# Attention and expert block on one core: set-up of the first head pair chunk by chunk, loops unrolled

## What was changed

- The set-up goes chunk by chunk (512 tokens each) instead of kind by kind, and uses all eight PSUM banks, those of scores and sums too.
- The first 20 maxima of head 0, and after them each second one, read q and k directly in pair_qk, where the projection leaves the high parts, and wait only for the chunk's high part; the others still read the copies made by DMA.
- Ahead of the first unit stand 16 maxima; the other 24 of head 0 are spread over steps 0 to 12, and the second head's maxima and the second pair's q and k are set at later steps of the first 36.
- For six of the eight q and k chunks of the first pair the low part is computed by GpSimd from a scaled copy that ScalarE writes to SBUF.
- Head 0's row comes in three parts: 8, 4 and 4 tiles.
- The scaling of the other pairs' weights goes from GpSimd to ScalarE, and two memsets of ops from GpSimd to VectorE.
- ScalarE, GpSimd and SyncE also have each pair's instructions written out; semaphore values are constants.

```diff
+EARLY = sum(t < NT // 2 for t, _ in MAXES)
+SET_UP = EARLY + BATCH
+SETUP_LO_ON_POOL = (("q", 1), ("k", 1), ("q", 2), ("k", 2), ("q", 3), ("k", 3))
+FIRST_DIRECT = 20
+FIRST_MAX_AT = (0, 2, 5, 7, 9, 12)
+FIRST_ROWS_AT = ((6, 8), (15, 12))
+SECOND_MAX_AT = (15, 17, 20, 22, 25, 28, 30, 33, 36, 38)
+SECOND_ROW_AT = (24, 41)
+SECOND_QK_AT = (16, 19, 21, 24, 27, 29, 32, 35)
...
+SETUP_ORDER = [[("x", 0)], [("x", 1)], [("latent", 0)], [("qk", 0, "q", 0)], [("qk", 0, "k", 0)], [("latent", 1)],
+               [max_of(0, 0, i) for i in range(4)], [("x", 2)], [("qk", 0, "q", 1)], [("qk", 0, "k", 1)],
+               [max_of(0, 0, i) for i in range(4, 8)], [("latent", 2)], [("x", 3)], [("qk", 0, "q", 2)],
+               [max_of(0, 0, i) for i in range(8, 12)], [("qk", 0, "k", 2)], [("latent", 3)], [("qk", 0, "q", 3)],
+               [("v", 0, 0, 0)], [("qk", 0, "k", 3)], [("row", 0, 0, 0, NT // 2)],
+               [max_of(0, 0, i) for i in range(12, 16)], [("v", 0, 0, 1)]]
...
-SET_UP = EARLY + BEFORE_ROW + 2 * BATCH
-SETUP_STEPS = number([[("x", g)] for g in range(NCH)] + _half[0] + _half[1]
-                     + [[("v", 0, 0)], [("v", 0, 1)]] + [[w] for w in _first[:EARLY + BEFORE_ROW] + [("row", 0, 0, "first")] + _first[EARLY + BEFORE_ROW:SET_UP]])
...
-            for half in range(2):
-                for w in "qk":
-                    for g in (2 * half, 2 * half + 1):
-                        item = place(SETUP_STEPS, "qk", w, g)
-                        sp.wait_ge(work_free[item.bank], item.turn + 1)
-                cols = slice(half * T // 2, (half + 1) * T // 2)
-                lay_out_for_max(0, for_max[0] if half else for_max_early, k_twin_first, cols)
-                lay_out_for_score(0, for_score[0] if half else for_score_early, cols)
+            wait_hi(sp, "qk", 0, "k", 1)
+            sp.dma_start(k_twin_first[HD:P, half[0]], pair_qk[rows, 2, half[0]]).then_inc(for_max[0], DMA)
+            wait_free(sp, "qk", 0, "q", 0)
+            wait_free(sp, "qk", 0, "k", 0)
+            sp.wait_ge(first_lo, 2)
+            sp.dma_start(ops[0][rows, QA:KA + 1, half[0]], pair_qk[rows, 0:3, half[0]]).then_inc(for_score_early, DMA)
+            sp.dma_start(ops[0][HD:P, QA:KA + 1:2, half[0]], pair_qk[rows, 0:4:3, half[0]]).then_inc(for_score_early, DMA)
+            sp.dma_start(ops[0][rows, KBS, half[0]], pair_qk[rows, 2, half[0]]).then_inc(for_score_early, DMA)
...
+                    if p + h == 0 and (i < FIRST_DIRECT or i % 2 == 0):
+                        wait_hi(pe, "qk", 0, "q", t // TPC)
+                        wait_hi(pe, "qk", 0, "k", g)
+                        r, queries, keys = slice(0, HD), pair_qk[:, 0, :], pair_qk[:, 2, :]
...
+                if kind == "qk" and p == 0 and (which, g) in SETUP_LO_ON_POOL:
+                    nc.scalar.activation(first_scaled[:, SETUP_LO_ON_POOL.index((which, g)), :], src, ACT.Copy, scale=scale) \
+                        .then_inc(work_free[item.bank], 1)
...
-            with act.Fori(0, PAIRS - 1) as p:
-                steps_of(p, BODY_STEPS, LEAD, far)
...
+            for i, (which, g) in enumerate(SETUP_LO_ON_POOL):
+                wait_free(pool, "qk", 0, which, g)
+                at, cols = 0 if which == "q" else 2, slice(g * CH, (g + 1) * CH)
+                nc.gpsimd.tensor_tensor(pair_qk[:, at + 1, cols], first_scaled[:, i, :], pair_qk[:, at, cols], ALU.subtract) \
+                    .then_inc(first_lo, 1)
...
-                nc.gpsimd.tensor_scalar(src, src, WS, None, ALU.mult).then_inc(scaled_w, 1)
```

More of the change, by code:

```diff
@@ L72 @@
 CONSTS = 9
+ROTATING = 4
 WORK_BANKS = 4
+SPLIT = ("x", "latent", "qk", "v", "turn", "experts", "gate")
 DMA = 16
@@ L86 @@
 TURNS = (13, 19, 31, 41)
[L89 to L108, removed]
-            break
[L110 to L114, removed]
-        for half in range(2):
[L116 to L120, removed]
-    else:
[L122 to L126, removed]
@@ new lines, with max_of @@
+SETUP_LO_ON_POOL = (("q", 1), ("k", 1), ("q", 2), ("k", 2), ("q", 3), ("k", 3))
[5 more added lines that the diff above has]
+SECOND_QK_AT = (16, 19, 21, 24, 27, 29, 32, 35)
+ALL = PAIRS * UB
+def max_of(p, h, i):
+    t, g = MAXES[i]
+    return "max", p, h, t, g, i
+STEPS = [[] for _ in range(ALL + LEAD)]
+for _k, _n in enumerate(FIRST_MAX_AT):
+    STEPS[_n] += [max_of(0, 0, i) for i in range(SET_UP + _k * BATCH, SET_UP + (_k + 1) * BATCH)]
@@ new lines @@
+for _n, _t in FIRST_ROWS_AT:
+    STEPS[_n].append(("row", 0, 0, _t, TPC))
+for _p in range(PAIRS):
+    for _phase in range(2):
+        _last = _p == PAIRS - 1
+        if _last and _phase:
+            break
+        _at, _of, _head = _p * UB + _phase * NU, _p + _phase, 1 - _phase
+        _second = _p + _phase == 0
+        for _half in range(2):
+            STEPS[_at + V_AT[_half]].append(("v", _of, _head, _half))
+        for _k in range(len(MAXES) // BATCH):
+            STEPS[_at + (SECOND_MAX_AT[_k] if _second else FIRST_MAX + APART * _k)] += \
+                [max_of(_of, _head, i) for i in range(_k * BATCH, (_k + 1) * BATCH)]
+        for _half in range(2):
+            STEPS[_at + (SECOND_ROW_AT if _second else ROW_AT)[_half]].append(("row", _of, _head, _half * NT // 2, NT // 2))
+    if _last:
+        for _i in range(2 * BLOCKS // TPC):
+            STEPS[_p * UB + NU + 3 + 4 * _i].append(("experts", _i))
+        STEPS[_p * UB + NU + 33].append(("gate",))
+    else:
+        for _i, _n in enumerate(QK_AT if _p else SECOND_QK_AT):
+            STEPS[_p * UB + _n].append(("qk", _p + 1, "qk"[_i // NCH], _i % NCH))
+    for _c, _n in enumerate(TURNS):
+        STEPS[_p * UB + NU + _n].insert(0, ("turn", _p, _c))
@@ new lines, in number @@
+def number(setup, steps):
+    k, s, others, turns, out = 0, 0, 0, [0] * (2 * ROTATING), []
+    rotate = 0
+    maxima = [0] * (2 * ROTATING)
+    for n, row in enumerate(setup + steps):
+        items = []
+        for w in row:
+            if n < len(setup) and w[0] in SPLIT and others >= ROTATING:
+                b = ROTATING + others % ROTATING
+                others += 1
+            elif n < len(setup) and w[0] in SPLIT:
+                b = others
+                others += 1
+            else:
+                b = rotate % ROTATING
+                rotate += 1
@@ L146, in number @@
             if w[0] == "max":
-                maxima[k % WORK_BANKS] = k // WORK_BANKS + 1
-            row.append(Item(k, s, w, k % WORK_BANKS, k // WORK_BANKS, tuple(maxima)))
+                maxima[b] = turns[b] + 1
+            items.append(Item(k, s, w, b, turns[b], tuple(maxima)))
+            turns[b] += 1
             k += 1
             s += w[0] in SPLIT
-        out.append(row)
-    return out
+        out.append(items)
+    return out[:len(setup)], out[len(setup):], turns
 def groups(row):
@@ L158, in groups @@
     for item in row:
-        if item.work[0] == "max" and item.work[4] % BATCH:
+        if item.work[0] == "max" and item.work[5] % BATCH:
             out[-1].append(item)
@@ L166, with row_dmas @@
 MID = next(i for i in range(NU) if UNITS[i][0] == NCH // 2)
[L169 to L182, removed]
-SET_UP = EARLY + BEFORE_ROW + 2 * BATCH
-_first = [("max", 0, t, g, i, "first") for i, (t, g) in enumerate(MAXES)]
-_half = [[[(kind, *what, g)] for kind, what in (("qk", "q"), ("latent", ""), ("qk", "k")) for g in (half, half + 1)]
-         for half in range(0, NCH, 2)]
-SETUP_STEPS = number([[("x", g)] for g in range(NCH)] + _half[0] + _half[1]
-                     + [[("v", 0, 0)], [("v", 0, 1)]] + [[w] for w in _first[:EARLY + BEFORE_ROW] + [("row", 0, 0, "first")] + _first[EARLY + BEFORE_ROW:SET_UP]])
[L189 to L201, removed]
+SETUP_ITEMS, STEP_ITEMS, ALL_BANK = number(SETUP_ORDER, STEPS)
+SETUP_BANK = [sum(item.bank == b for row in SETUP_ITEMS for item in row) for b in range(2 * ROTATING)]
+ROWS = [item.work for row in SETUP_ITEMS + STEP_ITEMS for item in row if item.work[0] == "row"]
+ITEMS = {item.work: item for row in SETUP_ITEMS + STEP_ITEMS for item in row}
+def row_dmas(p, h, last_tile=NT - 1):
+    return sum(w[2] == h and (w[1] < p or w[1] == p and w[3] <= last_tile) for w in ROWS)
 def defer(steps):
@@ L239, in opens, with closes @@
     return i == 0 or UNITS[i - 1][0] != UNITS[i][0]
-def closes(n, end=2 * UB):
-    if not (0 <= n < end and opens(n + 1)):
+def closes(n):
+    if not (0 <= n < ALL and opens(n + 1)):
         return None
     head, c, _, _ = unit(n)
-    return head, c, head * NCH + c + n // UB * ACCS
+    return head, c, n // NU * NCH + c
 def block_kernel(nc, x, w_kv_down, w_kv_up, w_q, w_out, W1, b1, W2, b2, Wg, bg, out):
@@ L396, in base, with wait_free, wait_hi @@
             return p * per if isinstance(p, int) else eng.snap(p * per)
+        def wait_free(eng, *work):
+            item = ITEMS[work]
+            eng.wait_ge(work_free[item.bank], item.turn + 1)
+        def wait_hi(eng, *work):
+            eng.wait_ge(hi_done, ITEMS[work].split + 1)
```

(265 more changed lines are left out.)

232 lines of the change are left out of this document (110 added, 122 removed).

## The computation

```python
# x: (1, 2048, 128); 16 heads of 64; 8 experts of 256, 2 of them chosen
latent_kv = x @ w_kv_down
kv = latent_kv @ w_kv_up
k, v = kv[..., :HD], kv[..., HD:]
q = x @ w_q
att = einsum('bqhd,bkhd->bhqk', q, k) * HEAD_SIZE ** -0.5
att = softmax(where(causal, att, -inf))
y = einsum('bhqk,bkhd->bqhd', att, v) @ w_out
x = layernorm(x + y)
x = layernorm(x + ffn(x))        # top-2 of 8 experts, relu
```

## Where the time went without the edit

| what | before |
|---|---|
| median of 3 runs | 805.28 us (805.04 to 806.91) |
| profiled execution | 804.53 us |
| its span | 802.8 us |
| TensorE busy | 773.0 us (96%) |
| GpSimd busy | 620.5 us (77%) |
| VectorE busy | 601.2 us (75%) |
| ScalarE busy | 469.3 us (58%) |

### Profiler output for the unedited kernel

The page is one execution under the profiler, slowest core; times in us unless marked ns, Lnnn a source line. Parts: engine busy times, 40 slices in busy tenths (PEclk is TensorE's granted clock), DMA queues, the critical chain, the costliest instruction groups (busy, mean ns, idle before and its releaser), DMA issues.

```text
span 802.8 us, 27816 instructions
## 1 busy us (share of the span) xinstructions
PE 773.0 (96%) x11373; PEld 507.9 (63%) x11373; DVE 601.2 (75%) x1556; ACT 469.3 (58%) x811; POOL 620.5 (77%) x632
## 2 busy tenths in 40 slices
PE   6899999999999999999999999999999999879996
PEld 2255666566656665666566656665666678757774
DVE  4878787878787878787868786878687723787887
ACT  4346666665666566666665666666666683235552
POOL 6678898889889898899799879988999994123443
PEclk9699999999999999999999999999999999999999
DMA  4620404040404040404040404130412400000000
GB/s 145 132 64 2 94 2 104 2 94 2 104 2 93 3 103 3 93 6 100 2 94 18 88 2 94 29 77 2 94 41 67 122 3 2 2 2 2 15 14 27
DMA packets 18796, 39.00 MB, mean 49 GB/s; under 512 B 2720, under 2 KB 10304, under 8 KB 18560
## 3 DMA queue, kind: packets, MB, share of 16 engines
q1 hardware_dynamic: 16624, 35.68, 20.0%
q10 hardware_dynamic: 2064, 1.70, 0.7%
HBM read 5.53 MB, written 1.05 MB: 8 GB/s over the span
## 4 chain that ended last, share of the span: by engine, by line
PE 73%; issue 11%; POOL 8%; DVE 2%; DMA 1%; POOLq 0%; ACT 0%; DVEq 0%; ACTq 0%
PE bank L591 14%; PE bank L588 14%; PE bank L607 10%; PE bank L542 10%; PE bank L608 8%; PE bank L618 8%; POOL prob_lo L1329 4%; POOL prob_lo L1309 4%; PE bank L490 2%; PE bank L491 2%; PE bank L492 2%; PE bank L590 2%; PE bank L553 2%; DVE part_max L1005 1%; DMA ops<-max_rows 1%
## 5 line engine op out<-in xcount | busy, mean ns | idle before, releaser
L1309 POOL TENSOR_TENSOR prob_lo<-prob 128x512 f16<-128x512 f32 (+1 forms) x576 | 556.5, 993 | 73.4 <-ACT prob L838 70.8
L838 ACT ACTIVATE prob<-bank 128x512 f32<-128x512 f32 (+1 forms) x576 | 329.0, 573 | 229.6 <-PE bank L591 218.0
L1005 DVE TENSOR_REDUCE part_max<-bank 128x1 f32<-128x512 f32 x384 | 238.2, 683 | 51.2 <-PE bank L542 49.5
L588 PE MATMUL bank<-ops 128*128 128x512 f16 (+3 forms) x640 | 222.1, 347 | 0.2 <-DMA ops<-max_rows 0.2
L591 PE MATMUL bank<-ops 96*128 96x512 f16 (+3 forms) x640 | 220.7, 350 | 0.0
L607 PEld LDWEIGHTS bank<-v_ext,prob 128*128 128x128 bf16 x2176 | 167.4, 99 | 80.1 <-issue 34.0
L607 PE MATMUL bank<-v_ext,prob 128*128 128x65 f16 x2176 | 212.6, 193 | 0.7 <-ACT prob L838 0.7
L608 PE MATMUL bank<-v_ext,prob 128*128 128x64 f16 x2176 | 211.4, 194 | 0.0
L608 PEld LDWEIGHTS bank<-v_ext,prob 128*128 128x128 bf16 x2176 | 156.4, 97 | 34.6
L618 PE MATMUL bank<-v_ext,prob_lo 128*128 128x65 f16 x2176 | 159.6, 193 | 0.9 <-POOL prob_lo L1309 0.8
L1002 DVE CUSTOM_DVE_ANT_0 bank<-bank,wide_max 128x128 f32<-128x128 f32 (+3 forms) x256 | 118.0, 523 | 14.9 <-PE bank L542 13.2
(11 more groups left out here) (165 smaller groups left out, 1170.1 us busy)
## 6 DMA issues: line engine op xcount, KB each, us to landing
ops<-pair_qk SPq DMA_DIRECT2D x62, 256.0 KB, 4.4
ops<-pair_qk SPq DMA_DIRECT2D x15, 512.0 KB, 4.6
w2T<-pair_qk SPq DMA_DIRECT2D x8, 256.0 KB, 5.6
w1T<-pair_qk SPq DMA_DIRECT2D x7, 256.0 KB, 5.9
w_cur<-w_all ACTq DMA_DIRECT2D x7, 192.0 KB, 4.7
x_sb<-in_L_attn_x_dram SPq DMA_DIRECT2D x4, 256.0 KB, 4.6
oT<-in_L_attn_w_kv_up_dram SPq DMA_DIRECT2D x1, 1024.0 KB, 8.3
ops<-pair_qk SPq DMA_DIRECT2D x8, 128.0 KB, 2.9
```

Source lines behind the costliest of these rows:

```text
L588: nc.tensor.matmul(part, ops[h][:, KA, keys], ops[h][:, QA, qs], start=True, stop=False)
L838: nc.scalar.activation(prob[:, n % RING, 0:width], score_bank[n % 2][:, 0:width], ACT.Exp).then_inc(exps, 1)
L1005: ins = nc.vector.tensor_reduce(part_max[:, t, g:g + 1], src[:, 0:n], AX.X, ALU.max)
L1309: nc.gpsimd.tensor_tensor(prob_lo[:, n % RING, 0:width], src, hi_of(src), ALU.subtract).then_inc(lo_pool, 1)
```

## Expected

TensorE was taken to set the end in the steady stretch, and VectorE the pace in the first 50 us, where time could be won. Sum: 805.3 - 9 + 1.5, about 797.5 us, range 793 to 803.

## Timing with the edit

New time over old: 1.0101, so slower.

| what | before | after |
|---|---|---|
| median | 806.06 us (4 runs) | 812.81 us (812.29 to 815.59, 4 runs) |
| ratio on record | 1 | 1.0101 (95% interval 1.0083 to 1.0119), 1.0% slower |
| after minus before | | 6.8 us between the medians, 8.6 us between the profiled executions |
| profiled execution | 804.53 us | 813.11 us |
| its span | 802.8 us | 811.4 us |

A forecast was written before the change was run, and what follows sets the result against it.

The forecast's parts named there:

- VectorE will hold TensorE now and then and give back 1 or 2 us.: Beside the first 36 units: 46 us of VectorE work against some 44 us of TensorE gives back 1 or 2 us.
- The row 8 to 10 us earlier, near 25 us.: Set-up: with maxima and low parts off VectorE's path, head 0's row, copied at 34.01 us before, comes 8 to 10 us earlier.
- First exponential near 29 or 30 us.: End of set-up: with the same 4.3 us behind the row, the first exponential starts near 29 or 30 us, from 38.33.
- An earlier start of 9 us is 9 us won.: Whole kernel: the sum takes 9 us off 805.3 us for the set-up's earlier row and first exponential.
- Unrolling at nothing.: Steady stretch: written-out instructions are priced at nothing, as no wait there points at a loop.
- The way to the other side: First units: half clock for 15 us costs 7 us, VectorE's queue of maxima 4 us more; ends at 807 us; slower 0.06.

## Review

### Why the prediction was wrong

It forecast 797.5 us and faster; the kernel took 812.8 us, 1.0% slower. Most of the loss is TensorE standing still eight times for a PSUM bank between units 16 and 48, counted by the starts of their exponentials: this stretch took 51.0 us (54.62 to 105.62 us), and 36.65 us in the kernel before (60.42 to 97.07 us). Step by step:

- *The main cause, which the prediction did not have.* The change moved the second pair's q and k chunks to steps that stand directly ahead of a batch of four maxima. With four rotating banks the batch's fourth maximum needs the chunk's bank, and VectorE frees it only behind one maximum. TensorE stopped eight times, 8.6 us of idle time where the kernel before had none; from the start of a batch's third maximum to that of its fourth it took 11.6 us at these eight places together, and in the kernel before the two start together. With VectorE's order turned round for those eight low parts and nothing else, the time went from 812.81 to 805.38 us, the waits to 1.4 us and the sum of 11.6 us to 4.6 us. The same placement put into the kernel before, where 56 chunks meet it, made 56 waits and 885.15 us out of 804.61. From that run one stop costs 1.35 us, so eight cost some 10.8 of the 14.4 us that were lost between units 16 and 48.
- *"VectorE will hold TensorE now and then and give back 1 or 2 us."* This is the step that failed. It set VectorE's 46 us of work against TensorE's 44 us and took the difference as the price. Volume was not what counted: from 50 to 90 us VectorE was busy 27.5 of 40 us, less than before (31.4), while TensorE was idle 7.4 us. The load itself was hardly new: 16 of the 24 maxima had stood beside the first units before. The price was in the order of the queue and in which bank comes next, which the sum of busy times can't show and the two lists of steps in the diff can.
- *The row 8 to 10 us earlier, near 25 us.* It came at 26.06 instead of 34.01 us, 8.0 us earlier. The size was right, its parts less so. Of the maxima only one batch of four, some 2.5 us, stood ahead of the row before and behind it now, not 4 us. VectorE was busy 16.1 instead of 21.4 us ahead of the row; the other 2.7 us are idle time of VectorE that went, which the prediction named (the maxima no longer wait for all of q and k) and gave no size.
- *First exponential near 29 or 30 us.* It came at 33.97 us. Behind the row ScalarE had six passes over the other pairs' weights to do, from 28.30 to 33.97 us. Three are the new scalings, which the prediction had priced at some 6 us together with six copies and let delay the start "partly". The other three had been ScalarE's before, at 24.64 us and inside its long wait for the first scores, where they cost nothing; in the changed kernel they stood in the way. Together they delayed the start in full. With them spread between the first units it started at 27.50 us.
- *An earlier start of 9 us is 9 us won.* Wrong too, and apart from the eight stops. Up to the first exponential TensorE was idle 11.5 us before (38.33 us, of them 26.8 busy) and 12.0 us after (33.97 us, 22.0 busy); in the first 50 us it was 12.8 (50 - 37.23) and 13.6 us (50 - 36.36). The earlier start removed no waiting: less TensorE work stood ahead of it (16 maxima instead of 24), and less of it ran at half clock (granted clock 0.99 instead of 0.87 up to the first exponential). Part of that work was handed on: eight more maxima and one chunk stood between exponentials 16 and 48 than in the kernel before, some 1.5 us of TensorE (four pairs of maxima at the 0.22 us of a pair, three matmuls at 0.22 us). With VectorE's order mended, the start was 4.8 us earlier (33.51 against 38.33 us) and exponential 48 was still 1.2 us late, at a total of 1.0002 of the kernel before. That run lost 7.4 us from exponential 16 to 48: 4.6 us at what is left of the eight stops, 0.8 us in one wait for an exponential, some 1.5 us of handed-on work, and 0.5 us that stay open.
- *Unrolling at nothing.* Right: 475.05 and 475.07 us for six pairs.
- *The way to the other side* (half clock in the first units, and VectorE's queue starving TensorE for 4 us) had the second half of the mechanism, at less than half its size (14.4 us were lost behind unit 16). The half clock went the other way: the granted clock over the first 50 us rose from 0.86 to 0.93.

### What to carry to other kernels

Where work rotates through a few PSUM banks, write down for each neighbouring pair of steps which bank the second one needs and where in the consumer's queue the first one's release stands; here a batch as long as the ring, put directly behind an item that two engines read, stopped TensorE at all eight places of the changed kernel, and at all 56 when all seven pairs of the kernel before got this placement, and VectorE was not overloaded: at one of the eight stops of the changed kernel it had just been idle for 0.89 us. A step without a batch between the two took the stop away; the release ahead of the new batch in the reader's program only shortened it (0.40 to 0.73 us were left of 1.16 to 1.54 us). And the start of the first unit is no measure of a set-up: count TensorE's idle time up to a unit behind which both kernels have done the same work.

### What the runs showed of the hardware

The half clock (1.2 GHz) came and went with small shifts of the set-up. The windows of 30 to 40 us had a granted clock of 0.50 before and 0.66 after; with VectorE's order turned round and ScalarE's six passes over the weights spread between the first units, the first 50 us were at full clock (1.00, TensorE busy 38.1 us of them), but the stretch from 665 to 710 us, at 1.00 with VectorE's order turned round alone, had 0.89. The expert stage from the last exponential to the end of the span took 133.1 us with the order alone (669.5 to 802.6 us) and 135.8 us with the weights between the units (666.5 to 802.3 us). The half clock alone doesn't explain the 2.7 us: with the second pair's chunks put back to the steps of the kernel before, the granted clock from 665 to 710 us was 0.92, and the same stage took 133.1 us (667.6 to 800.7 us). What starts the half clock there these runs don't settle either.

Two maxima that use different halves of TensorE's rows start at the same time (63.84 and 63.84 us in the kernel before), and the next two follow 0.22 us later (64.06 and 64.07 us), so a pair of them takes the time of one.
